# A causal attention block with adaptive layer norm: row maxima negated on GpSimd, output transpose ahead of PV

### Which function is being tuned?

```python
h = _layernorm(x, axis=-1) * (1 + ca) + sa
# inside the attention, b = 4, l = 512, 32 heads, hd = 16
q = (h @ Wq.T + bq); k = (h @ Wk.T + bk); v = (h @ Wv.T + bv)      # split into heads
scores = jnp.einsum('bhqd,bhkd->bhqk', q, k) / math.sqrt(hd)
scores = jnp.where(causal, scores, -jnp.inf)
att = jax.nn.softmax(scores, axis=-1)          # the row maxima are taken off before exp
out = jnp.einsum('bhqk,bhkd->bhqd', att, v)
x = x + ga * (out @ Wo.T + bo)
h = _layernorm(x, axis=-1) * (1 + cb) + sb
x = x + gb * feed_forward(h)                   # base product, 4 adapters, a router softmax
```

### Which lines change?

The two operations that make `NM` leave DVE. GpSimd makes them in three operations, ahead of its mask work of the same slot, the second of which negates the maxima `MB` in place; DVE waits on `s_nm` before it writes a half of `MB` anew. In the visit of slot 3 TensorE transposes the output of the previous group before the last two blocks of PV, and in that of slot 9 likewise.

```diff
@@ pe_visit
             if k == 3 and not first:
+                pe_out_transpose(pe, b, 2 * o - 2)
                 pe_pv(pe, b, 2 * o - 1, PV_ORDER[2:])
-                pe_out_transpose(pe, b, 2 * o - 2)
+            if k == 9 and not first:
+                pe_out_transpose(pe, b, 2 * o - 1)
             if k == 9 and o >= 0:
                 pe_pv(pe, b, 2 * o, PV_ORDER[2:])
-            if k == 9 and not first:
-                pe_out_transpose(pe, b, 2 * o - 1)
@@ dve_max
             bank_ = MX[ring_bank["max", 4 * b + o, k, h]]
+            if k % 6 == 0 and 8 * b + 2 * o + k // 6 > 1:
+                dve.wait_ge(s_nm, 8 * b + 2 * o + k // 6 - 1)
             wait_apart(dve, [s_mx[h]], at(b, 48, 12 * o + k + 1))
@@
-        def dve_neg_max(dve, b, e):
-
-            dve.wait_ge(s_mxf[0], at(b, 48, 6 * e + 6))
-            dve.wait_ge(s_mxf[1], at(b, 48, 6 * e + 6))
-            dve.wait_ge(s_mtp, at(b, 8, e))
-            nc.vector.tensor_scalar(NM[:, :, 0, :], MB[:, e % 2, :, :], -1.0, None, ALU.mult).then_inc(s_nmh, 1)
-            dve.wait_ge(s_nmh, at(b, 8, e + 1))
-            nc.vector.scalar_tensor_tensor(NM[:, :, 1, :], MB[:, e % 2, :, :], -1.0, NM[:, :, 0, :].bitcast(F32),
-                                           ALU.mult, ALU.subtract).then_inc(s_nm, 1)
@@ dve_slot
-            if k % 6 == 5 and not final:
-                dve_neg_max(dve, b, 2 * (o + 1) + k // 6)
@@
+        def pool_neg_max(pool, b, e):
+
+            pool.wait_ge(s_mxf[0], at(b, 48, 6 * e + 6))
+            pool.wait_ge(s_mxf[1], at(b, 48, 6 * e + 6))
+            pool.wait_ge(s_mtp, at(b, 8, e))
+            nc.gpsimd.tensor_scalar(NM[:, :, 0, :], MB[:, e % 2, :, :], -1.0, None, ALU.mult).then_inc(s_nmh, 1)
+            pool.wait_ge(s_nmh, at(b, 8, e + 1))
+            nc.gpsimd.tensor_scalar(MB[:, e % 2, :, :], MB[:, e % 2, :, :], -1.0, None, ALU.mult).then_inc(s_nmn, 1)
+            pool.wait_ge(s_nmn, at(b, 8, e + 1))
+            nc.gpsimd.tensor_tensor(NM[:, :, 1, :], MB[:, e % 2, :, :], NM[:, :, 0, :].bitcast(F32), ALU.subtract)\
+                .then_inc(s_nm, 1)
@@ pool_slot
+            if k % 6 == 5 and not final:
+                pool_neg_max(pool, b, 2 * (o + 1) + k // 6)
             if k % 3 == 2 and o >= 0:
                 pool_mask(pool, b, o, k)
```

More of the change, by code:

```diff
@@ L297, in adaln_block_kernel @@
         s_ex = [sem(f"s_ex{h}") for h in range(2)]
-        s_nmh, s_nm, s_mtp, s_mtd = sem("s_nmh"), sem("s_nm"), sem("s_mtp"), sem("s_mtd")
+        s_nmh, s_nmn, s_nm, s_mtp, s_mtd = sem("s_nmh"), sem("s_nmn"), sem("s_nm"), sem("s_mtp"), sem("s_mtd")
         s_mask = sem("s_mask")
```

### What does the profiler show before the change?

The page is one execution under the profiler, slowest core; times in us unless marked ns, Lnnn a source line. Parts: engine busy times, 40 slices in busy tenths (PEclk is TensorE's granted clock), DMA queues, the critical chain, the costliest instruction groups (busy, mean ns, idle before and its releaser), DMA issues. The chain is left out here.

```text
span 597.5 us, 12682 instructions
## 1 busy us (share of the span) xinstructions
PE 527.2 (88%) x4532; PEld 370.4 (62%) x4532; DVE 454.5 (76%) x1492; ACT 304.6 (51%) x607; POOL 173.7 (29%) x342
## 2 busy tenths in 40 slices
PE   0757859889999889999988999997989989999996
PEld 0446556556766557667656666674444677787884
DVE  4536837978988888889796888886763788779764
ACT  1330326657766566676665766764667232314040
POOL 2211011352222243222225222213382643223200
PEclk9996969999999899999998999999879999899999
DMA  7686262728459472674862637639884453414011
GB/s 213 218 106 96 41 79 73 94 35 114 66 77 114 110 99 39 89 103 68 155 83 45 94 62 100 93 46 160 302 286 163 65 152 51 138 26 133 26 70 72
DMA packets 47576, 62.08 MB, mean 104 GB/s; under 512 B 8248, under 2 KB 23928, under 8 KB 47514
## 3 DMA queue, kind: packets, MB, share of 16 engines
q1 hardware_dynamic: 47130, 60.22, 51.6%
q0 software_dynamic: 384, 1.05, 1.3%
HBM read 26.91 MB, written 8.66 MB: 60 GB/s over the span
## 5 line engine op out<-in xcount | busy, mean ns | idle before, releaser
L640 DVE CUSTOM_DVE_ANT_0 bank<-bank,tri 128x512 f32<-128x512 f32 (+3 forms) x512 | 240.7, 512 | 57.4 <-PE bank L368 53.6
L590 ACT ACTIVATE PR<-bank 128x512 f32<-128x512 f32 (+1 forms) x384 | 194.0, 528 | 86.8 <-PE bank L384 82.0
L754 POOL TENSOR_SCALAR_AFFINE_SELECT PR<-PR 128x256 f32<-128x256 f32 x256 | 95.1, 407 | 286.7 <-ACT PR L590 286.7
L368 PE MATMUL bank<-KS,QS 48*128 48x512 f32 (+3 forms) x512 | 144.1, 340 | 20.8 <-DVE MB L640 10.3
L384 PE MATMUL bank<-QS,KS 50*128 50x512 f32 (+3 forms) x512 | 140.0, 356 | 14.2 <-ACT PR L590 7.1
L445 PE MATMUL bank<-HT,WQ 64*128 64x512 f32 (+1 forms) x360 | 108.8, 407 | 7.4 <-issue 3.6
L368 PEld LDWEIGHTS bank<-KS,QS 48*128 48x128 f32 x512 | 88.9, 192 | 41.4 <-issue 18.0
L445 PE MATMUL bank<-HT,WK 64*128 64x512 f32 (+1 forms) x360 | 107.8, 406 | 0.5 <-DVE WK L1462 0.5
L384 PEld LDWEIGHTS bank<-QS,KS 50*128 50x128 f32 x512 | 83.4, 192 | 30.7 <-ACT PR L590 17.5
L424 PE MATMUL bank<-PR,V 128*17 128x512 f32 (+3 forms) x1024 | 86.1, 457 | 0.0
L449 PE MATMUL bank<-WV,HT 64*128 64x256 f32 x768 | 69.9, 302 | 2.3 <-DVE QE L676 1.2
(11 more groups left out here) (131 smaller groups left out, 539.8 us busy)
## 6 DMA issues: line engine op xcount, KB each, us to landing
QS<-QE SPq DMA_DIRECT2D x92, 128.0 KB, 4.7
KS<-KE SPq DMA_DIRECT2D x92, 128.0 KB, 6.5
ao_dram<-AO SPq DMA_DIRECT2D x16, 256.0 KB, 3.4
wm_late<-in_wmod SPq DMA_DIRECT2D x8, 512.0 KB, 7.1
AON<-ao_dram SPq DMA_DIRECT2D x4, 1024.0 KB, 8.6
X<-in_x SPq DMA_DIRECT2D x16, 256.0 KB, 7.0
out<-T SPq DMA_DIRECT2D x16, 256.0 KB, 2.0
XH<-in_x SPq DMA_DIRECT2D x3, 1024.0 KB, 8.2
```

The lines of the kernel that those rows point to most:

```text
L368: mm = nc.tensor.matmul(MX[ring_bank[entry]][:, off:off + n], QS[rows(h, 48), f, j, qb * 128:(qb + 1) * 128], KS[rows(h, 48), f, j, 0:n], ...
L590: nc.scalar.activation(PR[:, gi, 2 * h + jj, FILL_OFF[s]:FILL_OFF[s] + n], ST[h][:, 0:n], ACT.Exp, scale=HD ** -0.5).then_inc(s_ex[h], 1)
L640: last = nc.vector.tensor_tensor_reduce(out=bank_[:, off:off + n], in0=bank_[:, off:off + n], in1=tri[:, L - n:L], scale=1.0, scalar=NEG, ...
L754: last = nc.gpsimd.affine_select(out=part, in_=part, compare_op=ALU.is_ge, fill=0.0, base=0, pattern=[[0, 2], [1, 128]], channel_multiplie ...
```

### How long did it take before?

| What | Value |
|---|---|
| median of 3 runs (lowest to highest) | 603.36 us (600.97 to 605.73) |
| the profiled execution: own time, span | 599.21 us, 597.5 us |
| busy over the span: TensorE, DVE, ScalarE, GpSimd | 88%, 76%, 51%, 29% |
| TensorE and DVE busy from 100 to 150 us | 45.58 us, 43.16 us |
| from 150 to 200 us | 49.89 us, 42.40 us |
| from 200 to 250 us | 44.99 us, 42.58 us |
| from 250 to 300 us | 49.38 us, 43.01 us |
| from 300 to 350 us | 45.20 us, 41.35 us |
| from 350 to 400 us | 49.90 us, 43.23 us |

### Did it help?

The edit cost 0.88% of the run time.

The changed kernel takes 607.74 us (median of 20 runs, 604.08 to 611.83) where the kernel before takes 602.06 us (20 runs, 598.22 to 607.79). The ratio is 1.0088, with a 95% interval from 1.0062 to 1.0115: slower by 0.9%, some 5.3 us. Ratios here, and in the experiments, are of undisturbed runs alone, so they can differ a little from the quotient of the medians. The profiled execution took 607.06 us with a span of 605.2 us, against 599.21 and 597.5 us before; it is a single execution of each, and two executions of one kernel can lie several us apart.

A forecast was written before the change was run, and what follows sets the result against it. In the attention phase TensorE and DVE were taken to share the limit. Gains of 6 us (DVE relief) and 1 us (earlier transpose) less 3 us (held PV) made 4 us: 599.4 us, range 592 to 605 us.

The forecast's parts named there:

- PV held 0.1 us on average, 3 us in all: Attention phase: GpSimd's three new operations before the mask delay PV by 0.1 us on average, costing 3 us in all.
- the price of the operations: GpSimd's three operations between row maxima and mask: 0.2 to 0.3 us each, with hand-offs about 1 us.
- The slack: Between the mask's end at 228.25 and PV's start at 229.34, 1.1 us is left for GpSimd's new operations.
- About 6 us: Attention phase: of 15 us of TensorE idle time, relieving DVE of two small operations turns about 6 us into time.
- the three weaker stretches: Three of six 50 us stretches, like 200 to 250 us, with about 5 us of TensorE idle each, 15 us in all.
- 1 us: The earlier output transpose lets DVE's reciprocal, which waits 3.1 us per 100 us, start earlier: 1 us more gained.
- ScalarE's copy gains nothing: ScalarE's evacuation of the output gains nothing from the earlier transpose, as it needs PV as well.
- The way to a slower kernel: At 0.6 us per GpSimd operation, the mask ends about 1 us late; 0.3 us net lost in 32 visits gives 613 us.
- the estimated 21 us off DVE: Two small operations leaving DVE free about 0.66 us in each of 32 visits, 21 us of DVE time.

### Why was the prediction wrong?

The forecast was 4 us faster, 599.4 us, in a range of 592 to 605 us; the kernel took 607.74 us and became 5.3 us slower, 0.9%.

**The main cause.** GpSimd makes its three new operations ahead of the mask in the same slot, and PV can't start without the mask. TensorE then stands before PV where it never stood before: 6.8 us in matmuls over the execution. With the same operations on the same engines, but the mask first, the kernel took 599.07 us, ratio 0.9979 (0.9942 to 1.0017), against 1.0088 (1.0062 to 1.0115) as changed. The order alone is thus worth about 1.1%, some 6.6 us; executions at the same mean granted clock of TensorE, 0.940 to 0.944, averaged 600.6 and 607.4 us. With three more such operations it took 619.37 us in one run, and TensorE stood 23.6 us before PV. That the move to GpSimd carries the loss and the reordered transpose doesn't is shown as well: alone they gave 1.0084 (1.0044 to 1.0125) and 1.0005 (0.9961 to 1.0049).

**"PV held 0.1 us on average, 3 us in all": the step that failed.** Holding PV cost some 6.6 us and not 3. The mechanism was seen in the prediction, and the price of the operations was right: about 1 us estimated, 0.85 us measured. The slack was wrong. It was read from one visit of TensorE to the group of heads, 228.25 to 229.34 us, 1.1 us. For the very next group it was 0.78 us (mask done at 239.71, PV at 240.49), and in the steady stretches, 18 groups in which no rows are normalized, every second group is of that kind. The delay was also more than the operations: GpSimd first waits for DVE's last maxima, 0.19 us in a steady visit (1.04 us of delay in all, for 0.78 us of slack), and over 1 us where DVE is behind (exponentials ready at 208.67, GpSimd's start at 209.81). The steady groups alone lost 2.85 us, close to the 3 us for the whole. The groups in which DVE also normalizes the next batch had single waits of up to 1.22 us for the mask, and the last batch one of 1.10 us; what these cost in time isn't parted from the lower granted clock that some of them had.

**"About 6 us" from the relief of DVE: mis-sized, and half of the error or more.** With the mask freed, the relief stands with the reordered transpose alone and is worth 0.21%, about 1.3 us, with an interval from 3.5 us won to 1.0 us lost. (Executions with a mean granted clock of 0.940 to 0.944 put it at 2.6 us, from only three of the kernel with the mask first.) The prediction counted 15 us of TensorE's idle time in the three weaker stretches (by its own rows 5.01 + 4.42 + 4.80 = 14.2 us) and gave DVE some 40% of it. TensorE's recorded waits for DVE's maxima were 10.3 us in the whole execution, and only 3.0 us of them went away. The 16 us that DVE is less busy (454.5 to 438.1 us) came back, with other waits, as DVE idle before the maxima, 57.4 to 95.8 us. In the steady stretches, where TensorE is busy nearly all the time, the kernel with the mask first takes 201.59 us for 201.06 us. That the relief would pay only in the weaker stretches held: one group with the normalization, at a granted clock of 1.00 in both, went from 13.42 to 12.93 us.

**"1 us" from the earlier output transpose: nothing that can be measured.** With the transpose alone moved, the 18 steady groups took 201.20 us for 201.06 us, and the ratio of 1.0005 is uncertain by 0.4% either way. DVE's 12.6 us of waiting ahead of the reciprocal fell to 1.1 us, but DVE's time wasn't what the groups waited for. That ScalarE's copy gains nothing held: its wait changed its name from the transpose to PV and kept its length.

**The way to a slower kernel** was named with the right mechanism, a mask that ends after PV could start, but with a condition that didn't have to come true: it wanted 0.6 us for each operation. (Its price, 0.3 us net for each group, isn't derived from the 1 us by which it has the mask late.) They took 0.22 to 0.25 us and the mask was late all the same, as the slack was smaller and GpSimd started later.

**Whether the two engines got in each other's way.** The Trainium skill, "Perfetto Trace Analysis", section "Optimizing Scalar/DVE Operations", says that offloading to GpSimd may make sense if DVE is saturated, but might not help between these two, as they share a read port of SBUF. Here no contention shows, and the loss went away with the order alone, the same operations on both engines: DVE's maximum took 512 ns on average before and 514 ns after, GpSimd's mask 407 and 408 ns. The same page, section "Tensor Engine Instruction (MATMUL, LD_WEIGHTS)", calls ACT, DVE and GPSIMD strict FIFO. The traces agree: the exponentials were ready at 208.67 us, and the mask stood until 210.78 us behind operations of its own queue that it doesn't depend on.

### What carries over to other kernels?

An engine that is idle two thirds of the time can still be on the path: before work is put ahead of something in its queue, read the slack of what stands behind it (the time from its end to the start of what needs it), in every kind of visit and not in one, and add the new wait that the queue takes on. Work with more slack goes behind work with less; here the maxima's operations had 1.1 us to spare behind the mask in the visit that was read, and ahead of it they cost 0.9%. And the worth of time taken off an engine is sized by the waits of the limiting engine for it, not by the time taken off: here the estimated 21 us off DVE met 10.3 us of TensorE's matmul waits for the maxima, of which 3.0 us went away.

### What did the runs show of the hardware that was not expected?

Small GpSimd operations were cheap: 0.186 us for an affine select on one element per partition, 0.25 us for a multiplication by a constant on 16, and 0.22 us for a subtraction of two inputs on 16. The next one starts 0.33 to 0.34 us behind when it waits on a semaphore for the former (238.79, 239.13, 239.46). Three without waits between them took 0.68 us by the record and delayed the next by 0.64 us.

The granted clock made one and the same stretch of work 17.20 or 15.63 us long within a single execution (mean granted clock 0.90 and 1.00, where 1.00 is the level of 2.4 GHz and 0.90 is a mean that holds some time at 1.2 GHz). The long one begins right behind a PV that had stood 1.21 us for the mask, at 113.33 us. The traces don't settle whether that idle time brought the lower clock on: the stretch that begins at 314.91 us follows a PV that had stood 0.91 us and ran at 1.00, and a stretch at 0.90 also occurs in the kernel before (312.10 to 329.29 us, 17.19 us), where nothing holds PV. With the output transpose alone moved, where nothing holds PV either, the three such stretches took 18.47, 17.17 and 18.42 us at 0.82, 0.90 and 0.81. So a held PV isn't needed for the lower clock.
